# Input normalisation: one batch in a prologue, the other seven as tiles within the attention

### Which function is being tuned?

```python
xn  = layernorm(layernorm(x)) * gamma            # both over the 256 channels
q, k, v = heads(xn @ Wq), heads(xn @ Wk), heads(xn @ Wv)
q, k = rotary(q) * 64 ** -0.5, rotary(k)
kt  = einsum('bhnd,hde->bhne', k, W_bilinear)
x   = x + heads_joined(softmax(q @ kt.T) @ v) @ Wo
h   = layernorm(layernorm(x)) * ln1_g + ln1_b
h   = gelu(h @ ternary(w1).T + b1)               # ternary: clip(round(w / mean|w|), -1, 1) * mean|w|
x   = x + (layernorm(h) * ln2_g + ln2_b) @ ternary(w2).T + b2
```

### What was edited?

`prepare_weights` and `normalise_inputs` go. A `prologue` normalises batch 0 alone (two steps of 512 rows), with both layer norms in one: the variance `v` becomes `v * (1 + EPS) + EPS * EPS`, and its power -0.5 is the one factor. It leaves the two parts of x in `XT`, the first two groups of projection weights in `W`, and the four groups in DRAM by stores that the attention waits for later. The other seven batches are normalised in the spans of the attention, one tile of 128 rows in each span, with two tiles in flight; the tile goes to DRAM by its two parts, and the last tile of a batch goes straight into `XT`. The weights of the last stage are loaded raw during the last two spans and split or made ternary in the last span.

```diff
+def prologue(nc, x, wqkv, wbil, gamma, cos_in, ident_in, w_scr, XT, W, WB, stage, tables, ident, gam, w_out):
...
+            for u in two:
+                sp.dma_start(xin[u][:, :, :], xv[u]).then_inc(x_in[u], 16)
...
+            for g in range(GROUPS):
+                sp.wait_ge(w_hi, g + 1)
+                sp.wait_ge(w_lo if g < 2 else w_lo_pool, g % 2 + 1)
+                sp.dma_start(w_scr[g], parts[g].bitcast(F)).then_inc(w_out, 16)
+            sp.wait_ge(table_in, 16)
...
+            for g in range(2, GROUPS):                      # GpSimd
+                pool.wait_ge(w_hi, g + 1)
+                nc.gpsimd.tensor_tensor(parts[g][:, 1], raw[:, g, :, :], parts[g][:, 0], ALU.subtract).then_inc(w_lo_pool, 1)
...
+            weights(0)                                      # ScalarE
+            act.wait_ge(small_in, 32)
+            turned(0)
+            weights(1)
+            turned(1)
...
+            statistics(0)                                   # VectorE
+            statistics(1)
+            norm(0)
+            norm(1)
+            weights(0)
...
+            low(0)
+            low(1)
+            weights(1)
...
 def attention(...):
+        def has_tile(k):
+            return k <= T - PAIRS
...
+                wait(sp, x_stored[0], 64 * b)               # SP, load_xt
+                at_rest()
+                wait(sp, x_stored[1], 64 * b - 16)
+                at_rest()
+                sp.dma_start(XT[:, :, :, 0:N - P].bitcast(F), xt_scr[b, :, :, :, 0:N - P]).then_inc(xt_in, 16)
...
+                        if jj == 0 and q == 1 and has_tile(k):                       # GpSimd
+                            wait(pool, x_var, t + 3)
+                            wait(pool, x_normed, t + 2)
+                            nc.gpsimd.tensor_tensor(xrs[:, :], xvar[:, :], halfpow[:, :], ALU.pow).then_inc(x_rs, 1)
...
+                    if q == 2 and has_tile(k):                                       # ScalarE
+                        wait(act, x_turned, t + 3)
+                        wait(act, x_stored[u], 16 * ((t >> 1) + 1))
+                        for kt in range(KT):
+                            nc.scalar.activation(xparts[u][:, 0, kt, :], X[1][:, kt * P:(kt + 1) * P], ACT.Copy,
+                                                 scale=gam[:, kt:kt + 1]).then_inc(x_hi, 1)
...
+            def statistics(t, u):                                                    # VectorE
+                wait(dve, x_in, 16 * (t + 3))
+                nc.vector.bn_stats(xstats[:, :], xin[u][:, :]).then_inc(x_stats, 1)
...
+                nc.vector.bn_aggr(xmv[:, :], xstats[:, :]).then_inc(x_aggr, 1)
...
+                nc.vector.tensor_scalar(xvar[:, :], xmv[:, 1:2], 1.0 + EPS, EPS * EPS, ALU.mult, ALU.add).then_inc(x_var, 1)
+            def normalise(t, u):
+                wait(dve, x_rs, t + 3)
+                wait(dve, x_turned, t + 2)
+                nc.vector.tensor_scalar(xn[:, :], xin[u][:, :], xmv[:, 0:1], xrs[:, 0:1], ALU.subtract, ALU.mult).then_inc(x_normed, 1)
+            def x_low(t, u):
...
+                for kt in range(KT):
+                    nc.vector.scalar_tensor_tensor(xparts[u][:, 1, kt, :], X[1][:, kt * P:(kt + 1) * P], gam[:, kt:kt + 1],
+                                                   xparts[u][:, 0, kt, :], ALU.mult, ALU.subtract).then_inc(x_lo, 1)
...
+            def last_weights(q):                            # in span T - 1: sums, then ternary(0), ternary(1), Wo's remainder
...
+                    if q == 2 and has_tile(k):
+                        normalise(t, u)
+                        x_low(t, u)
                     if q == 2 and attn:
                         invert(t, 0)
+                    if k == T - 1:
+                        last_weights(q)
                     if q == 3:
...
+                        if has_tile(k):
+                            statistics(t + 1, 1 - u)
...
                     wait(pe, x_red[1], 16 * (t + 1) + 4 * q)                         # TensorE, max_score
+                    if q == 3 and has_tile(k):
+                        wait(pe, x_lo, 2 * (t + 3))
...
+                        if has_tile(k):                                              # TensorE, after the values of quarter 2
+                            wait(pe, x_normed, t + 3)
+                            wait(pe, x_red[1], 16 * (t + 1) + 12)
+                            for kt in range(KT):
+                                last = nc.tensor.transpose(X[1][:, kt * P:(kt + 1) * P], xn[:, kt * P:(kt + 1) * P], ident[:, :])
+                            last.then_inc(x_turned, 1)
```

More of the change, by code:

```diff
@@ L26 @@
 ROUND = 1.5 * 2.0 ** 23
[L29 to L41, removed]
+def prologue(nc, x, wqkv, wbil, gamma, cos_in, ident_in, w_scr, XT, W, WB, stage, tables, ident, gam, w_out):
+    STEPS, ST = 2, 4
+    two = range(2)
     with ExitStack() as ctx:
@@ L54, in prepare_weights @@
[L54 to L66, removed]
+        xin = [sb(f"x_in{u}", [P, ST, DIM], F) for u in two]
+        xn = [sb(f"x_normed{u}", [P, ST, DIM], F) for u in two]
+        stats = [sb(f"stats0{u}", [P, ST, 6], F) for u in two]
+        mv = [sb(f"mv0{u}", [P, ST, 2], F) for u in two]
@@ new lines, in prologue @@
+        var = [sb(f"var0{u}", [P, ST], F) for u in two]
+        rs = [sb(f"rs0{u}", [P, ST], F) for u in two]
+        halfpow = sb("halfpow0", [P, ST], F)
+        bank = [[ctx.enter_context(nc.psum_tensor(f"xt_bank{u}{k}", [P, ST * P], F)) for k in range(KT)] for u in two]
+        x_in, w_in = [sem(f"x0_in{u}") for u in two], [sem(f"w0_in{g}") for g in range(GROUPS)]
+        b_in, small_in, table_in, cleared = sem("b0_in"), sem("small0_in"), sem("tables0_in"), sem("wb0_cleared")
+        stats_made, aggr_made, var_made, rs_made, x_normed, x_turned, x_hi, x_lo = (sem(n) for n in (
+            "x0_stats", "x0_aggr", "x0_var", "x0_rs", "x0_normed", "x0_turned", "x0_hi", "x0_lo"))
@@ L67, in prepare_weights @@
+        w_hi, w_lo, w_lo_pool, wb_made, pow_const = (sem(n) for n in ("w0_hi", "w0_lo", "w0_lo_pool", "wb0_made", "pow0_const"))
+        carrier = sem("carrier0")
         blk = ctx.enter_context(nc.Block())
+        xv = x.rearrange("(s t p) c -> s p t c", p=P, t=ST)
+        wv = wqkv.rearrange("(t p) g c -> g p t c", p=P)
+        parts = [W[0][:, :, :, :], W[1][:, :, :, :], stage[0], stage[1]]
         @blk.sync
         def _(sp):
-            sp.dma_start(raw[:, :, :, :], wqkv.rearrange("(t p) g c -> p t g c", p=P)).then_inc(w_in, 16)
+            for u in two:
+                sp.dma_start(xin[u][:, :, :], xv[u]).then_inc(x_in[u], 16)
+            sp.dma_start(ident[:, :], ident_in).then_inc(small_in, 16)
+            sp.dma_start(gam[:, :], gamma).then_inc(small_in, 16)
+            for g in two:
+                sp.dma_start(raw[:, g, :, :], wv[g]).then_inc(w_in[g], 16)
@@ L72, in _ @@
             sp.wait_ge(cleared, 1)
-            for e in range(2):
+            for e in two:
                 sp.dma_start(braw[e * DH:(e + 1) * DH, :, e * DH:(e + 1) * DH],
                              wbil.rearrange("(g e) d c -> e d g c", e=2)[e]).then_inc(b_in, 16)
[L76 to L87, removed]
@@ new lines, in _ @@
+            sp.wait_ge(table_in, 16)
+        @blk.gpsimd
+        def _(pool):
+            nc.gpsimd.memset(braw[:, :, :], 0.0).then_inc(cleared, 1)
+            nc.gpsimd.memset(halfpow[:, :], -0.5).then_inc(pow_const, 1)
+            pool.wait_ge(pow_const, 1)
+            for u in two:
+                pool.wait_ge(var_made, u + 1)
+                nc.gpsimd.tensor_tensor(rs[u][:, :], var[u][:, :], halfpow[:, :], ALU.pow).then_inc(rs_made, 1)
+            for g in range(2, GROUPS):
+                pool.wait_ge(w_hi, g + 1)
+                nc.gpsimd.tensor_tensor(parts[g][:, 1], raw[:, g, :, :], parts[g][:, 0], ALU.subtract).then_inc(w_lo_pool, 1)
@@ L94, in _, with weights @@
         @blk.scalar
         def _(act):
[L96 to L101 removed]
+            def weights(g):
+                act.wait_ge(w_in[g], 16)
+                nc.scalar.activation(parts[g][:, 0], raw[:, g, :, :], ACT.Copy).then_inc(w_hi, 1)
@@ new lines, in turned @@
+            def turned(u):
+                act.wait_ge(x_turned, u + 1)
+                for k in range(KT):
+                    nc.scalar.activation(XT[:, 0, k, u * ST * P:(u + 1) * ST * P], bank[u][k][:, :], ACT.Copy,
+                                         scale=gam[:, k:k + 1]).then_inc(x_hi, 1)
+            weights(0)
[3 more added lines that the diff above has]
+            turned(1)
+            act.wait_ge(b_in, 32)
+            nc.scalar.activation(WB[:, :, :], braw[:, :, :], ACT.Copy, scale=DH ** -0.5).then_inc(wb_made, 1)
@@ new lines, in _, with statistics, norm, low @@
+            for g in range(2, GROUPS):
+                weights(g)
+        @blk.vector
+        def _(dve):
+            def statistics(u):
+                dve.wait_ge(x_in[u], 16)
+                for i in range(ST):
```

(230 more changed lines are left out.)

137 lines of the change are left out of this document (14 added, 123 removed).

### What does the profiler show before the change?

How to read it: one execution, slowest core, us unless ns; L and a number is a source line. 1 busy time by engine, 2 the same in 40 slices (tenths; PEclk the granted TensorE clock), 3 DMA queues, 4 the chain that set the end, 5 groups by cost and what they waited for, 6 DMA issues and landing times. The chain is left out here.

```text
span 3949.9 us, 70988 instructions
## 1 busy us (share of the span) xinstructions
PE 3551.8 (90%) x22106; PEld 2306.0 (58%) x22106; DVE 2914.6 (74%) x4456; ACT 1704.8 (43%) x3109; POOL 2787.5 (71%) x1383
## 2 busy tenths in 40 slices
PE   0113999999999999999999999999999999699999
PEld 0002556565665656565666656565656665488888
DVE  4555777777777777777777777777777776499998
ACT  1000344444444444444444444444444444355555
POOL 0111688888888888888888888888888889322222
PEclk9999999999999999999999999999999999899999
DMA  5223111111111111111111111111121102133332
GB/s 207 93 96 123 49 59 74 55 50 52 73 52 55 49 71 49 53 49 76 50 52 55 74 63 49 74 49 56 49 77 51 49 33 84 60 97 96 96 96 75
DMA packets 178936, 273.44 MB, mean 69 GB/s; under 512 B 16928, under 2 KB 111776, under 8 KB 172192
## 3 DMA queue, kind: packets, MB, share of 16 engines
q1 hardware_dynamic: 160928, 244.05, 17.4%
q10 hardware_dynamic: 17664, 25.17, 1.7%
HBM read 131.28 MB, written 69.73 MB: 51 GB/s over the span
## 5 line engine op out<-in xcount | busy, mean ns | idle before, releaser
L443 POOL TENSOR_TENSOR prob_sum<-prob_sum,prob 128x1024 f32<-128x1024 f32 x768 | 1891.0, 2462 | 285.6 <-ACT prob L498 244.9
L498 ACT ACTIVATE prob<-scores 128x512 f32<-128x512 f32 x2048 | 1089.8, 599 | 928.7 <-PE scores L629 915.5
L567 DVE TENSOR_REDUCE row_max<-max_scores 128x1 f32<-128x512 f32 x1536 | 1010.6, 686 | 423.7 <-PE max_scores L666 407.1
L775 PE MATMUL attn_out<-prob,v 128*64 128x512 f32 x4096 | 929.2, 595 | 0.0
L617 PE MATMUL scores<-q_hi,k_hi 64*128 64x512 f32 x2048 | 821.1, 403 | 2.8 <-issue 2.8
L621 PE MATMUL scores<-q_hi,k_lo 64*128 64x512 f32 x2048 | 795.5, 391 | 0.0
L625 PE MATMUL scores<-q_lo,k_hi 64*128 64x512 f32 x2048 | 794.9, 390 | 0.0
L629 PE MATMUL scores<-neg_max,ones_rows 64*128 64x512 f32 x2048 | 793.4, 389 | 0.1
L775 PEld LDWEIGHTS attn_out<-prob,v 128*64 128x64 f32 x4096 | 285.6, 137 | 555.4 <-issue 554.2
L547 DVE RECIPROCAL sum_inverted<-shared 128x512 f32<-128x512 f32 x128 | 429.6, 3356 | 234.9 <-PE shared L672 234.7
L666 PE MATMUL max_scores<-k_hi,q_hi 64*128 64x512 f32 x1536 | 550.3, 412 | 16.6 <-DVE row_max L567 7.2
(11 more groups left out here) (125 smaller groups left out, 5166.3 us busy)
## 6 DMA issues: line engine op xcount, KB each, us to landing
w_group<-w_parts SPq DMA_DIRECT2D x32, 1536.0 KB, 6.3
k_swapped<-sin_products SPq DMA_DIRECT2D x256, 128.0 KB, 2.0
q_swapped<-sin_products SPq DMA_DIRECT2D x256, 128.0 KB, 2.1
attn_normalised<-z_stage SPq DMA_DIRECT2D x128, 256.0 KB, 2.0
v<-attn_normalised SPq DMA_DIRECT2D x64, 512.0 KB, 4.0
x_turned_parts<-xt_parts ACTq DMA_DIRECT2D x16, 1024.0 KB, 4.5
xt_batch<-x_turned_parts SPq DMA_DIRECT2D x8, 2048.0 KB, 10.8
x_in<-in_x SPq DMA_DIRECT2D x16, 512.0 KB, 3.7
```

What stands on the lines that cost most here:

```text
L443: nc.gpsimd.tensor_tensor(psums[half][:, :, :], a, prob[:, n % RING, :, :], ALU.add).then_inc(added, 1)
L498: nc.scalar.activation(prob[:, n % RING, e, :], S[e][n % 2][:, :], ACT.Exp).then_inc(exped[e], 1)
L567: nc.vector.reduce_max(mx[1 - u][:, e, n // 2, n % 2:n % 2 + 1], bank_of(e, jj)[:, :], axis=AX.X)\
L775: nc.tensor.matmul(O[rows(e), :], V[k // 2 % 2][:, j, col:col + DH], prob[:, n % RING, e, :], start=j == 0, stop=j == 7).then_inc(pv_made[ ...
```

### How fast was the old version?

| | |
|---|---|
| time, median of 3 runs (lowest to highest) | 3954.01 us (3952.8 to 3954.13) |
| the profiled execution: time, span | 3951.74 us, 3949.9 us |
| mean granted TensorE clock | 0.992 |
| TensorE matmul busy | 3551.8 us, 90% |
| TensorE weight load busy | 2306.0 us, 58% |
| VectorE busy | 2914.6 us, 74% |
| GpSimd busy | 2787.5 us, 71% |
| ScalarE busy | 1704.8 us, 43% |
| DMA | 273.44 MB, mean 69 GB/s |

### What was expected?

The prediction took TensorE as the limit in the attention, 99.80 of 100 us. It summed 3954 - 311 (head) + 47 (tiles) + 8 (contention and first spans) = 3698 us, range 3668 to 3745 us.

### What happened to the run time?

| | before | after |
|---|---|---|
| time, median (lowest to highest) | 3954.02 us (3952.8 to 3954.13), 4 runs | 3697.39 us (3696.75 to 3700.11), 4 runs |
| the profiled execution: time, span | 3951.74 us, 3949.9 us | 3700.11 us, 3698.3 us |
| TensorE matmul busy | 3551.8 us, 90% | 3555.3 us, 96% |
| VectorE busy | 2914.6 us, 74% | 3004.4 us, 81% |
| GpSimd busy | 2787.5 us, 71% | 2802.3 us, 76% |

A forecast was written before the change was run, and what follows sets the result against it.

The forecast's parts named there:

- The head: Start of the kernel: first projection near 45 us instead of about 356 us, saving 311 us; loads about 20 us of it.
- The tiles on TensorE: In the attention: 59 tiles, two transposes of 0.27 us each, 0.55 us, about 0.8 us with semaphore waits: 47 us.
- The normalising: In the attention: normalising, splits and statistics fit on VectorE and ScalarE; the reciprocal is delayed by less than a microsecond, without counted wait.
- The rival that would have made it slower: In each pair: the per-tile chain closes on TensorE, 6.9 us for 59 pairs, 407 us, about 4058 us; slower: 0.02.
- The last pair and the first spans: Ternary weights hide on VectorE in the last pair; 4 us for contention and 4 us in the first two spans, guesses.

### Why was the prediction right in the total, and where its steps were wrong?

**The main cause.** The kernel is 256.6 us faster because the preparation at the head, 355.9 us in which TensorE had some 31 us of transposes to do, is down to 32.3 us, and only 61.7 us of it come back as tiles in the attention: with the tiles left out altogether the kernel took 3635.68 us instead of 3697.39, and the spans of its loop 2923.6 us, as in the kernel before (2923.7). Another 7.7 us come back in the last pair, which now makes the last stage's weights.

**The head: right mechanism, a term mis-sized.** The prediction put the first projection near 45 us: 20 us of loads, 3.7 us for each of GpSimd's two weight remainders, and for statistics, transposes and the block's start and end the rest, about 18 us, which no row showed. The loads ended at 20.4 us and the remainders took 3.4 us each. The rest was the term that failed: VectorE was through with the statistics, the normalising and the splits of x at 16.95 us, while the loads still ran, and from GpSimd's last remainder at 26.85 us to the first projection at 32.29 it was 5.4 us. This is 12.7 us in the kernel's favour.

**The tiles on TensorE: the transposes were over-sized.** The prediction charged 0.55 us a tile, two rows of 0.27 us. With each tile's transposes done twice the kernel took 22.0 us more, but only 0.23 us more in an ordinary span (the 47.45 us from one pair of heads to the next); about half of the 22.0 lies in six longer spans, in five of which TensorE had paused for 1.8 to 2.3 us and the granted clock fell to 1.2 GHz. So a tile's two transposes cost about 0.23 us: these rows overlap, and their starts are 0.11 us apart in the middle of the four. That TensorE has no slack there and pays each of them was right. The six longer spans, one in each eight, were no term of the prediction: with the tiles they took 303.1 us, without them 287.4, 10 us more than the six tiles cost elsewhere; why was not traced.

**The normalising: the step that failed.** The prediction held that normalising, splits and statistics lie on engines "which have room", and allowed 0.25 us a tile for semaphore waits. The room was there, VectorE was 74% busy; but the instruction that TensorE waits for did not take the 0.35 us that it takes in the head, where GpSimd is nearly idle. In the attention it took 2.55 us: GpSimd runs one 2.4 us addition behind the other, and in 56 of the 59 tiles the normalising starts within 0.06 us of the start of one and ends 0.15 us behind its end. Two early tiles that came 0.50 and 1.53 us into an addition took 2.05 and 1.03 us, again till 0.15 us after it, and one with no addition running took 0.40: the instruction is held, not slowed. With the form of the instruction that also sums its row and leaves out the factor by the row's deviation, at the same place and beside the same addition, it took 0.47 us, TensorE's 30.3 us of waits were gone and the kernel took 3657.95 us, 39.4 us less. So a tile's normalising costs 0.65 us in an ordinary span (0.67 as 39.4 over 59), where 0.25 had been allowed. The Trainium skill, SBUF — State Buffer, section "Who interferes with whom", says that VectorE and GpSimd share one pair of ports, that a plain `tensor_scalar` can take that pair and the form that writes its accumulator does not, and that the one that comes second waits for the whole instruction of the first. The trace agrees in the lengths, 2.55 us against 0.47 us beside the same addition; which of the two came second it does not settle, as in 30 of the 56 tiles VectorE's recorded start is the earlier one, by at most 0.06 us.

**The rival that would have made it slower** was that the chain of transposes, splits and the reciprocal closes on TensorE in every pair, 6.9 us a span, which would have given 4058 us. It did not come: TensorE waited for the split remainders once, 0.8 us in all.

**The last pair and the first spans.** The prediction let the ternary weights hide in the last pair, where VectorE has little else to do, and gave 4 us to contention there and 4 us to the first two spans, as guesses. They were 7.7 and 0.9 us. In the last pair GpSimd is the engine that sets the end, and its 22 operations are busy 54.2 us instead of 47.7: six that overlap VectorE's weight work take 0.7 to 2.0 us longer than before, up to 4.38 us where 2.34 is usual. GpSimd also waits 1.3 us once for ScalarE's probabilities. It looks like the same conflict with the engines in the other roles; it is read from the trace, and no run took the weight work away.

**The sum.** Foreseen were -311 + 47 + 8 = -256 us. Measured were -323.6 + 61.7 + 7.7 + 0.9 + 1.4 = -252 us, and 256.6 between the medians. The total came out by two errors of 13 and 15 us that cancelled, which is luck: the head was shorter and the tiles dearer than foreseen. Within the tiles, too, transposes that were too dear stood against a normalising that was too cheap.

### What carries over to other kernels?

A duration measured where another engine was idle is not the duration where that engine is busy: before work is moved to VectorE beside a busy GpSimd, ask which of its instructions TensorE waits for, and look for a form that is not held there. The form tried here gives up the factor, so a full replacement would have to apply it elsewhere; no run tried one. Price added matmuls by the distance between starts, not by the sum of overlapping rows, and read what a doubled one costs span by span, as other effects can come with it. And when a forecast meets the total, hold its terms against the marks of the two traces all the same: here two of them were off by about a quarter (12.7 of 45 us, 15 of 62 us).

### What did the runs show of the hardware that was not expected?

The hold is not an average of half an operation. In 56 of the 59 tiles VectorE comes to its instruction within 0.06 us of the start of a GpSimd addition, so nearly all of the 2.4 us is lost each time: the median was 2547 ns and the longest 2603. With the form that is not held it comes as close, within 0.09 us in as many tiles, so the closeness is not made by the hold; what sets it was not traced. By the recorded starts VectorE was even ahead of the addition, by at most 0.06 us, in 30 of the 56, and it was held there as well. The same plain instruction took 400 ns in the attention when no addition ran, so neither its form nor its operands make it slow by themselves. It seems to work both ways: in the last pair a GpSimd addition took 4.38 us, having started while VectorE ran a 3.36 us subtraction of two SBUF tiles, and ended 2.19 us after it.
